# A graph network kernel: count matrix built in steps of 17 nodes and five sets of edges instead of 13 nodes and four

**Profile.** How to read it: one execution, slowest core, us unless ns; L and a number is a source line. 1 busy time by engine, 2 the same in 40 slices (tenths; PEclk the granted TensorE clock), 3 DMA queues, 4 the chain that set the end, 5 groups by cost and what they waited for, 6 DMA issues and landing times.

```text
span 1193.7 us, 38149 instructions
## 1 busy us (share of the span) xinstructions
PE 1102.7 (92%) x15631; PEld 1003.2 (84%) x15631; DVE 858.4 (72%) x2323; ACT 630.6 (53%) x1180; POOL 59.7 (5%) x106
## 2 busy tenths in 40 slices
PE   7778877679999999999999899999999999999996
PEld 4666766669999999999984799679989989998885
DVE  4999889984444443444471643689999999999997
ACT  2777677760000000000011411489999999999996
POOL 1000000001111111111000011100000000000000
PEclk9998679999999999999999899999999999999999
DMA  5555445520000000000000000000000000000010
GB/s 78 73 76 76 63 66 74 71 56 3 3 3 3 2 3 2 2 3 3 2 2 1 2 3 2 2 25 13 24 13 24 13 23 13 24 13 24 13 29 13
DMA packets 135931, 28.04 MB, mean 23 GB/s; under 512 B 132609, under 2 KB 133093, under 8 KB 135778
## 3 DMA queue, kind: packets, MB, share of 16 engines
q1 hardware_dynamic: 132816, 25.25, 12.6%
q10 hardware_dynamic: 2962, 0.58, 0.3%
HBM read 24.97 MB, written 0.85 MB: 22 GB/s over the span
## 4 chain that ended last, share of the span: by engine, by line
PE 66%; DVE 10%; ACT 1%; issue 1%; ACTq 0%; DVEq 0%
PE bank L2081 33%; PE bank L2211 15%; PE bank L2207 7%; DVE Mr L1635 3%; PE bank L2024 3%; PE bank L2277 3%; PE bank L2016 2%; PE bank L1816 1%; DVE Mr L1645 1%; PE bank L2167 1%; ACT Mr L974 1%; PE bank L2103 1%; DVE spare L1591 0%; DVE F L1519 0%; PE bank L2008 0%
## 5 line engine op out<-in xcount | busy, mean ns | idle before, releaser
L2081 PE MATMUL bank<-GH,C 128*128 128x128 f16 x7100 | 397.7, 219 | 0.0
L2081 PEld LDWEIGHTS bank<-GH,C 128*128 128x128 f16 x7100 | 396.9, 98 | 0.1
L2211 PE MATMUL bank<-F,Mr 128*128 128x260 f16 (+1 forms) x2538 | 315.2, 258 | 6.8 <-DVE Mr L1645 3.6
L2211 PEld LDWEIGHTS bank<-F,Mr 128*128 128x128 f16 x2538 | 211.0, 97 | 27.5 <-DVE Mr L1645 4.4
L1635 DVE TENSOR_TENSOR Mr<-Mr,C 128x640 f16<-128x640 f16 x461 | 212.5, 489 | 21.6 <-ACT Mr L974 19.5
L818 ACT ACTIVATE plo<-bank 128x256 f32<-128x256 f32 (+1 forms) x84 | 30.2, 361 | 357.5 <-PE bank L2081 346.0
L1266 DVE TENSOR_TENSOR S<-bank,plo 128x256 f32<-128x256 f32 (+1 forms) x84 | 33.2, 395 | 213.3 <-ACT plo L818 213.2
L2207 PE MATMUL bank<-FN,C 128*128 128x130 f16 x1850 | 177.5, 220 | 0.3
L974 ACT ACTIVATE Mr<-cold,eaT 128x640 f16<-128x640 f32 x231 | 172.0, 820 | 9.2 <-PE bank L2211 7.1
L974 ACT ACTIVATE Mr<-eaT 128x640 f16<-128x640 f32 x230 | 171.2, 819 | 7.2 <-PE bank L2211 6.0
L1864 PE MATMUL bank<-ohk,ohp 128*128 128x150 f16 x968 | 118.5, 250 | 59.4 <-DVE ohp L1076 42.7
(11 more groups left out here) (277 smaller groups left out, 1043.6 us busy)
## 6 DMA issues: line engine op xcount, KB each, us to landing
raw<-in_edges_dram SPq DMA_DIRECT2D x237, 68.0 KB, 2.4
cold<-minus_dram SPq DMA_DIRECT2D x10, 320.0 KB, 3.4
eaT<-minus_dram SPq DMA_DIRECT2D x9, 320.0 KB, 3.3
xs<-in_x_dram SPq DMA_DIRECT2D x1, 800.0 KB, 4.3
out_dram<-xs SPq DMA_DIRECT2D x4, 160.0 KB
raw<-in_edges_dram ACTq DMA_DIRECT2D x5, 68.0 KB, 3.3
dsts<-in_dst_dram SPq DMA_DIRECT2D x1, 240.0 KB
dsts<-in_dst_dram ACTq DMA_DIRECT2D x1, 180.0 KB
```

The lines of the kernel that those rows point to most:

```text
L2081: last = pe.matmul(bank[:, b, jj * 2 * D:(jj + 1) * 2 * D], C[:, t, (t0 + jj) * P:(t0 + jj + 1) * P], GH[:, par, t, :], start=t == 0 and j ...
L2211: return pe.matmul(bank[:, k, a_:z_], Mr[:, mi % RB, j * P:(j + 1) * P], F[:, t, a_:z_], start=start, stop=t == T - 1)
```

**Timings so far.**

- time, median of three: 1187.07 us (1185.75 to 1187.61)
- the profiled execution: 1195.53 us, span 1193.7 us
- granted clock, mean of the profiled execution: 0.972
- busy, share of the span: PE 92%, PEld 84%, DVE 72%, ACT 53%, POOL 5%
- the chain that ended last: PE 66%, DVE 10%, ACT 1% of the span

**Reference program.**

```python
x = _layernorm(x + _L0_gnn_ref(x, src, dst))      # 10 hops: segment_sum((h * norm_src)[src], dst), norms from the degrees
x = _layernorm(x + _L1_gnn_ref(x, edge_index, edge_attr_32, ...))
    # agg = segment_sum(x[src] + (edge_attr @ We + be), dst); a two-layer network with batch norm on it
x = _layernorm(x + _L2_gnn_ref(x, ...))           # 2 hops
x = _layernorm(x + _L3_gnn_ref(x, edge_index, ...))   # attention with 4 heads, softmax over the edges of a node
```

**Patch.** A step now takes 17 nodes and 640 edges in five sets, eight steps make a group, and there are 23 groups: 184 steps for 242, 920 sets of edges for 968. The sets' node ranges are 6, 7, 8, 7 and 3 nodes wide (before 6, 9, 7 and 4), so the keys of a step are 778 columns with padding, against 652, and a step has five products of 775 columns in all, against four of 650. The one-hots of a group are made in two units of four steps, each with a slot of its own. The order of VectorE's and ScalarE's side work within a group moves with it, the wait for the positions (s_pl) goes behind the key compares of the first unit, and the odd 23rd group is written out behind the loops of each engine. 640 edges to no node follow the last one in DRAM, for 512.

```diff
-    W = 13
-    K = 4
-    WG = 11
-    G = 22
+    W = 17
+    K = 5
+    WG = 8
+    G = 23
...
-    PART = ((0, 0, 6), (2, 6, 13), (1, 2, 11), (3, 9, 13))
-    NODES = ((0, 6), (2, 11), (6, 13), (9, 13))
+    PART = ((0, 0, 6), (2, 6, 14), (4, 14, 17), (1, 3, 10), (3, 10, 17))
+    NODES = ((0, 6), (3, 10), (6, 14), (10, 17), (14, 17))
...
-    UNITS = ((0, 3), (3, 7), (7, WG))
+    UNITS = ((0, 4), (4, WG))
...
-        HALVES = ((0, 6), (6, WG))
+        HALVES = ((0, 4), (4, WG))
...
+            for half in range(2):
+                sp.wait_ge(s_lo, 2 * (G - 3) + half + 1)
+                load_half(G - 1, 0, half)
...
-            sp.wait_ge(s_lo, (G - 1) * 2)
+            sp.wait_ge(s_lo, G * 2)
...
             def build_group(i, par, more, before_it=True):
                 for w in range(WG):
-                    if w == 6 and before_it:
+                    if w == 4 and before_it:
                         act.wait_ge(s_mea, i * 2 + par)
                     evict(i, par, w)
-                    if w == 3:
+                    if w == 2:
                         low_attrs(i, par, 1)
-                    if more and w == 9:
+                    if more and w == 6:
                         low_attrs(i, par + 1, 0)
-                    if more and w in (5, 10):
-                        high_attrs(i, par + 1, w // 10)
-                    if more and w == 4:
+                    if more and w in (3, 7):
+                        high_attrs(i, par + 1, w // 7)
+                    if more and w == 5:
                         positions(i, par + 1)
-                    if w == 6 and before_it:
+                    if w == 4 and before_it:
                         edge_part(i * 2 + (par - 1))
...
             build_group(G // 2 - 1, 0, True)
-            build_group(G // 2 - 1, 1, False)
+            build_group(G // 2 - 1, 1, True)
+            build_group(G // 2, 0, False)
...
-                o = (par + u) % SLOTS * U
+                o = (par * NU + u) % SLOTS * U
...
+                if u == 0:
+                    v.wait_ge(s_pl, i * 2 + (par + 1))
                 v.tensor_tensor(ohp[:, o:o + n].rearrange("p w k (n e) -> p (w k) n e", e=2), pairs(iota_p[:], n * K),
...
             def build_group(i, par, more):
-                v.wait_ge(s_pl, i * 2 + (par + 1))
                 c.here()
-                for u in range(NU):
-                    build_unit(i, par, u)
-                    if u == 1:
-                        rest(i, par, 1)
-                    elif more and u == 2:
-                        rest(i, par + 1, 0)
-                    if more and u:
-                        keys(i, par + 1, u - 1)
+                build_unit(i, par, 0)
+                rest(i, par, 1)
+                build_unit(i, par, 1)
+                if more:
+                    keys(i, par + 1, 0)
+                    rest(i, par + 1, 0)
+                    keys(i, par + 1, 1)
...
+            pe.wait_ge(s_ohj, G)
+            for w in range(WG):
+                if w == 2:
+                    edge_part(G - 2)
+                window(G // 2, 0, w, False)
```

More of the change, by code:

```diff
@@ L638, in _ @@
             pool.memset(eahl[:, :, 2 * DE:2 * DE + 1], 1.0).then_inc(s_iota, 1)
-            pool.wait_ge(s_iota, 10)
+            pool.wait_ge(s_iota, 11)
             pool.wait_ge(s_x, 16)
@@ L734, in _ @@
                 act.dma_start(o_, i_).then_inc(s_w1, 16)
-            act.wait_ge(s_iota, 10)
+            act.wait_ge(s_iota, 11)
             def positions(i, k):
@@ L781, in build_group @@
                         act.activation(weT[:], bank[0:D, 6, 0:S1], ACT.Copy).then_inc(s_weT, 1)
-                    if w == 8 and not before_it:
+                    if w == 7 and not before_it:
                         act.wait_ge(s_ew, 1)
@@ L1028, in _ @@
                 v.tensor_scalar(starts_row[:, b * P:(b + 1) * P], bank[0:1, b, 0:P], -float(ROW), 0.0, ALU.add, ALU.max).then_inc(s_startrow, 1)
-            v.wait_ge(s_iota, 7)
+            v.wait_ge(s_iota, 8)
             def pairs(ap, n):
@@ L1840, in _ @@
             begin(1)
-            pe.wait_ge(s_iota, 10)
+            pe.wait_ge(s_iota, 11)
             pe.wait_ge(s_cst, 3)
@@ L1857, in window @@
                 u = [u_ for u_ in range(NU) if UNITS[u_][0] <= w][-1]
-                o = (par + u) % SLOTS * U + w - UNITS[u][0]
+                o = (par * NU + u) % SLOTS * U + w - UNITS[u][0]
                 if w == UNITS[u][0]:
@@ L1890, in _ @@
                         pe.matmul(bank[0:D, 6, 0:S1], weS[:], ident[0:S1, 0:S1], start=True, stop=True).then_inc(s_wet, 1)
-                    if not par and w == 7:
+                    if not par and w == 6:
                         pe.wait_ge(s_weT, 1)
@@ L2342 @@
                                        _np.asarray(inputs["edge_attr_32"]).view(_np.int32)], axis=1)
-    after = _np.zeros((512, packed["edges"].shape[1]), packed["edges"].dtype)
+    after = _np.zeros((640, packed["edges"].shape[1]), packed["edges"].dtype)
     after[:, 1] = 3200
```

**Effect.** New time over old: 1.0309, so slower.

| | before | changed |
|---|---|---|
| time, median | 1186.46 us (6 runs) | 1225.62 us (6 runs, 1221.89 to 1228.42) |
| ratio | | 1.0309, 95% interval 1.0274 to 1.0344 |
| span of the profiled execution | 1193.7 us | 1220.1 us |
| build, first key product to the degree sum | 25.3 to 261.1: 235.8 us | 24.8 to 289.6: 264.8 us |
| behind the build | 932.6 us | 930.5 us |

The kernel became 3.1% slower by the ratio, 39 us between the two medians, and all of it lies in the build. The two profiled executions differ by less than the medians, because that of before took 1195.5 us, some 9 us over its median.

What follows compares the result with a forecast made beforehand. VectorE was taken to bound the build at full clock, PE at the lower clock. Groups fall from 140 to 132 and 90 to 85 us, 13 less, against 1 to 2 us of cost: 11 less, 1176 us, range 1170 to 1183.

Steps and rivals of the forecast that it cites:

- VectorE bounds the build, and its work per group falls to 9.0 us: Count-matrix build at full clock: VectorE sets the pace; a group falls from 10.0 to 9.0 us, 140 us to 132.
- the coarser exchange: Build: a first unit of four steps instead of three and a longer last PE step cost 1 to 2 us.
- The share of slow-clock groups stays as it was, eight of 22: Build: fourteen full-clock groups become 14.6, and eight groups at the lower clock become 8.4.
- A slow-clock group takes 10.2 us, as PE sets its pace: Build at lower clock: PE-bound groups fall from 11.3 to about 10.2 us, 90 us to 85.
- The other side: Build: VectorE waits for ScalarE's f16 copies, or PE for units; 0.6 us more per group, about 1190 us; slower 0.10.
- Loads, later stages, general path: Edge loads not in the way, stages behind the build unchanged; switch to the slower general path given a few per cent.

**Why the prediction was wrong.**

The forecast was 1176 us with a range of 1170 to 1183; the changed kernel took 1225.62 us, 3.1% more than before. The main cause of the measured outcome is a ring of waits through a single buffer, made longer by a lower granted clock: a group of the build took 10.2 to 12.5 us where VectorE has 9.2 us of work, and the granted clock was at half for about half of the build (mean 0.74 against 0.91 in the profiled execution of before). With a second attribute buffer, earlier copies into it, and idle products in PE's pause the same kernel took 1167.55 us, 58 us less, at a clock of 1.00 in the build. What lowers the clock was not settled.

1. *VectorE bounds the build, and its work per group falls to 9.0 us.* The work was nearly right: with the second buffer and the idle products together VectorE was busy for 160.00 of 160.00 us and a group took 9.2 us (before, at full clock, 10.3 rather than the 10.0 taken), so the work fell by 1.1 us a group against 1.0 forecast. That this work would still run without a break was the step that failed. The forecast added durations, put 1 to 2 us in all on the coarser exchange, and did not redo the order of the waits. ScalarE copies the attributes of a group to f16 in two halves, into a single buffer; VectorE subtracts the copy to get the remainder, and PE reads the buffer. The change puts the remainder of the next group's first attribute half behind the second of two units, while that half becomes free only after PE's four steps of the first unit. First unit ready, PE's four steps, eviction, ScalarE's copy, remainder, keys, next first unit: 10.1 us round at full clock. VectorE's wait for the copy went from 8.9 to 52.5 us. With a second buffer and ScalarE's copies moved forward it was 0.4 us and the kernel took 1182.04 us, 44 less; with three units a group in the order of before, and the single buffer, it was 0.4 us too and the kernel took 1200.01 us.

2. *The share of slow-clock groups stays as it was, eight of 22.* It did not stay: the granted clock was at half for about half of the build. The eight themselves were read from an execution of 1195.53 us at a mean clock of 0.972, some 9 us over the median of before; most executions of before ran at 0.98 to 0.99. PE used to pause twice a group at full clock, for 1.2 to 1.5 us; now it paused once, for 1.9 to 3.4 us; whether that lowered the clock was not separated from the rest of what changed on PE. With eight idle products of 512 columns in the pause, and all real work as it was, the clock was 0.99 and the kernel took 1187.79 us, 38 less. The clock thus depends on what PE is given to do, and the forecast took it as fixed. The ring does not explain it alone: with three units and the wait gone the clock was still 0.76, and 0.83 with the second buffer. The Trainium skill, "TensorE: Matmul & The Clock Gate", Part 1, says of the clock that "the default state is throttled, and activity releases the throttle". The trace agrees: with more work on PE, if useless, the mean clock of the build was 0.99 against 0.74.

3. *A slow-clock group takes 10.2 us, as PE sets its pace.* The size was off: it was scaled from 11.3 us, a mean over a stretch at clock 0.77, in which groups took 10.3 to 12.4 us. PE's step took 1.27 us at the lower level, so eight steps and the edge part are some 10.9 us, which is the longest that a group took with the second buffer in. In the changed kernel PE did not even set the pace; it idled 1.9 to 3.4 us a group and the ring took up to 12.5 us.

4. *The other side.* The forecast did name the right risk, VectorE waiting for ScalarE's f16 copies, but priced it at 0.6 us more a group and about 1190 us. Measured were 2.4 us a group on average, against 0.4 before. At full clock the wait is 0.85 us. The rest went with the lower clock: with the idle products, at a clock of 0.99, the wait averaged 0.9 us.

5. *Loads, later stages, general path.* These held: the rest of the span was 930.5 us against 932.6, and VectorE and PE showed no wait for edge loads behind the first group. The edges fitted the narrower ranges: the stages behind the build took as long as before, so the general path was not taken.

In sums of medians: near the full clock on both sides (1183.29 before, 1187.79 changed) the change costs some 4.5 us, because the ring's extra 0.85 to 0.9 us a group, 20 us, eats what the larger instructions save, 16 us; the other 38 us of the changed kernel are the clock's. That 20 us is 1187.79 less 1167.55, and the 16 us are 1183.29 less 1167.55. The split depends on the order of the remedies: with the buffer first it is 44 us, and the idle products then give 14.

The Trainium skill, "Perfetto Trace Analysis", "Identifying Performance Opportunities", says that the same gap repeating on an engine that should be saturated can mean that there is not enough SBUF or PSUM for the next tile. The trace agrees: the gap came once in each of 22 groups ahead of the same instruction, and a second buffer with earlier copies removed it. So did three units in the order of before, with the single buffer.

**What to carry to other kernels.**

When a change enlarges units or moves work within a loop, redo the rings and not only the sums: for each single buffer, walk from the last reader of one round through the next writer and back, and compare the length with the busiest engine's work; here 10.1 us against 9.3. Treat the clock as something that a schedule can change: a ring that passes through PE grows when PE slows down, and here the mean clock fell from 0.91 to 0.74 with the new schedule. Eight idle products in a pause were a cheap test of how much of the loss was the clock's.

**What was not expected of the hardware.**

Idle products on an engine that was 93% busy over the span made the kernel 38 us faster (1225.62 to 1187.79 us). The low clock came without any long stop of PE: with the second buffer alone PE was busy for 179 of 227 us of the build, its longest pause there was 2.2 us, and the mean granted clock was 0.83. With the idle products added to that no pause behind the first group was over 0.7 us, and the clock was 1.00. The length of the pause alone does not sort the cases. In the kernel before the clock was 1.00 from 33 to 98 us and fell to 0.50 at 100 us, in the middle of PE's work, and PE's pauses just ahead of the fall, 1.44 and 1.24 us, were those of the groups at full clock (windows, with the clock third from the end, then PE's first products behind the two pauses):

```profile
33.00:98.00 65.00, 45.13 (x639) 39.24 (x636) 65.00 (x148) 49.48 (x115) 0.00 (x0) 1.00 0.55 76
100.00:101.00 1.00, 0.86 (x9) 0.67 (x8) 1.00 (x2) 0.24 (x2) 0.00 (x0) 0.50 0.72 101
```

```profile
94.35 0.45 PE L1864 MATMUL bank<-ohk,ohp 128*128 128x150 f16 x4 [1.44 <-ACT C L758]
98.01 0.45 PE L1864 MATMUL bank<-ohk,ohp 128*128 128x150 f16 x4 [1.24 <-ACT C L758]
```

Whether it is the length of the pause or PE's total of work that counts, these runs do not tell apart, since the idle products change both; which of the two, or what else, lowers the clock stays open.
